# A graph network on one core: the picks read from PSUM in steps, one bias product, six and five gathered tiles in turn

## What was changed

Four things change. (1) `picked` is laid out by feature and then by candidate, so that the multiply reads PSUM in steps of 16 floats and the reduce reads neighbours in SBUF, where it read in steps of 16 floats. (2) GpSimd gathers six tiles in even chunks and five in odd ones; TensorE and VectorE pick eight and nine. (3) The picks have five banks, the fifth being the one in which ScalarE showed the window to VectorE; the window is now shown in a free part of the bank of `slot_sums`, and ScalarE copies the messages before the window. (4) The sums for the bias keep all 84 columns in each of four groups of partitions (the unwritten ones are zeroed once a pass), ScalarE copies 420 columns instead of 360, and one bias product takes the place of four.

```diff
@@ -22,7 +22,7 @@
 AC = NT * P
 W = 16
 
-POOL_T = (6, 6)
+POOL_T = (6, 5)
 PE_MAX = CH - min(POOL_T)
 POOL_MAX = max(POOL_T)
 PAIRS = (PE_MAX + 1) // 2
@@ -39,7 +39,6 @@
 EW = ECH * HIDDEN
 QW = WIN * 4
 TW = CH * QW
-XC = -(-CH // 4) * WIN
 XW = CH * WIN * FEAT
 MLP_T = 6
 MLP_ROWS = 1 + MLP_T * EDGE_FEAT
@@ -77,13 +76,13 @@
         hidden_ring = [carve(CW) for s in range(4)]
         key_row = [carve(EC // 2).bitcast(f16) for s in range(4)]
         key_hot = [carve(KEYS * EC // 2).bitcast(bf16) for s in range(2)]
-        picked = carve(PE_MAX * FEAT * LOWS).rearrange("p (j b f) -> p j b f", f=FEAT, b=LOWS)
+        picked = carve(PE_MAX * FEAT * LOWS).rearrange("p (j f b) -> p j f b", f=FEAT, b=LOWS)
         xsrc_rows = [carve((CH + 1) * FEAT) for s in range(4)]
         xsrc = [row.rearrange("p (j f) -> p j f", f=FEAT) for row in xsrc_rows]
         window_all = carve(CHUNKS * SLOTS)
         low_hot = carve(CHUNKS * PE_MAX * (LOWS + 1) // 2).bitcast(bf16).rearrange("p (j b) -> p j b", b=LOWS + 1)
         window = [carve(SLOTS) for s in range(2)]
-        sums_sb = [carve(TW + XC) for s in range(2)]
+        sums_sb = [carve(TW + SLOTS) for s in range(2)]
         msg_sb = [carve(SLOTS) for s in range(2)]
         slots_sb = [carve(FEAT, SLOTS) for s in range(2)]
         place = [carve(SPAN, SLOTS) for s in range(2)]
@@ -146,7 +145,7 @@
         bih = sb("bih", [P, GATES])
         bhh = sb("bhh", [P, GATES])
         w2q = sb("w2q", [P, 4, HIDDEN])
-        b2_rows = sb("b2_rows", [P, 4, HIDDEN])
+        b2_rows = sb("b2_rows", [P, HIDDEN])
         fold = sb("fold", [P, FEAT])
         iota = sb("iota", [P, SPAN])
         iota_h = sb("iota_h", [P, 2 * P], bf16)
@@ -173,7 +172,8 @@
         bank = [psum[i // 2][:, (i % 2) * 512:(i % 2) * 512 + 512] for i in range(8)]
         adj_sum = [bank[u][:, 0:LS * W].rearrange("p (l n) -> p l n", n=W) for u in range(PER)]
         mlp_bank, base_bank, xw_bank, count_bank = bank[4:6], bank[4:6], bank[6], bank[7]
-        sum_bank, window_bank, slot_bank, place_bank, pick_bank = *bank[0:4], bank[4:8]
+        sum_bank, slot_bank, place_bank, pick_bank = bank[0], bank[2], bank[3], bank[4:8] + bank[1:2]
+        window_shows = slot_bank[:, SPAN * 2:SPAN * 2 + SLOTS]
 
         tables = [None] + [nc.dram_tensor(f"table_dram{k}", [P, NT * FEAT], f32).ap() for k in range(1, 5)]
         rows = [None] + [t.rearrange("p (t f) -> (p t) f", f=FEAT) for t in tables[1:]]
@@ -469,13 +469,13 @@
                 if g > 0 or later(c, 1):
                     act.wait_ge(xwin_ready, c + g * CHUNKS)
                 act.wait_ge(window_copied, c + (1 + g * CHUNKS))
-                nc.scalar.activation(window_bank[:, 0:SLOTS], window[s], ACT.Copy).then_inc(window_shown, 1)
+                nc.scalar.activation(window_shows, window[s], ACT.Copy).then_inc(window_shown, 1)
 
             def copy_sums(g, c, s):
                 act.wait_ge(summed, c + (1 + g * CHUNKS))
                 if later(c, 2):
                     act.wait_ge(slotted, c + (g * CHUNKS - 1))
-                nc.scalar.activation(sums_sb[s], sum_bank[:, 0:TW + XC], ACT.Copy).then_inc(sums_copied, 1)
+                nc.scalar.activation(sums_sb[s], sum_bank[:, 0:TW + SLOTS], ACT.Copy).then_inc(sums_copied, 1)
 
             def copy_msg(g, c, s):
                 act.wait_ge(slotted, c + (1 + g * CHUNKS))
@@ -509,10 +509,10 @@
                             if later(c, 2):
                                 copy_slots(g, c - 2, s)
                             copy_sums(g, c, s)
+                            if later(c, 1):
+                                copy_msg(g, c - 1, 1 - s)
                             if within(c, 1):
                                 copy_window(g, c + 1, 1 - s)
-                            if later(c, 1):
-                                copy_msg(g, c - 1, 1 - s)
                         steps(act, step)
                         copy_slots(g, CHUNKS - 2, 0)
                         copy_msg(g, CHUNKS - 1, 1)
@@ -713,11 +713,11 @@
                     dve.wait_ge(pick_done, pairs_until(g, c) + (j // 2 + 1))
                     low = low_hot[:, ds(c * PE_MAX + j, m), 0:LOWS]
                     nc.vector.tensor_tensor(
-                        picked[:, j:j + m, :, :], pick_bank[j // 2][:, 0:m * LOWS * FEAT].rearrange("p (j b f) -> p j b f", j=m, f=FEAT),
-                        low.rearrange("p j (b o) -> p j b o", o=1).to_broadcast([P, m, LOWS, FEAT]), ALU.mult
+                        picked[:, j:j + m, :, :], pick_bank[j // 2][:, 0:m * LOWS * FEAT].rearrange("p (j b f) -> p j f b", j=m, f=FEAT),
+                        low.rearrange("p j (o b) -> p j o b", o=1).to_broadcast([P, m, FEAT, LOWS]), ALU.mult
                     ).then_inc(picked_low, pair_count(s, j))
                 dve.wait_ge(picked_low, pairs_until(g, c) + PAIRS)
-                nc.vector.tensor_reduce(xsrc[r][:, POOL_T[s]:CH, :], picked[:, 0:mine, :, :].rearrange("p j b f -> p j f b"), AX.X, ALU.add).then_inc(xsrc_ready, 1)
+                nc.vector.tensor_reduce(xsrc[r][:, POOL_T[s]:CH, :], picked[:, 0:mine, :, :], AX.X, ALU.add).then_inc(xsrc_ready, 1)
 
             def split(of, to, left, made, link):
                 link(nc.vector.tensor_copy(to(0), of))
@@ -741,7 +741,7 @@
                 nc.vector.tensor_tensor(
                     xwin[s].rearrange("p (j n i) -> p j n i", n=WIN, i=FEAT),
                     xsrc[r][:, 0:CH, :].rearrange("p j (o i) -> p j o i", o=1).to_broadcast([P, CH, WIN, FEAT]),
-                    window_bank[:, 0:SLOTS].rearrange("p (j n o) -> p j n o", n=WIN, o=1).to_broadcast([P, CH, WIN, FEAT]),
+                    window_shows.rearrange("p (j n o) -> p j n o", n=WIN, o=1).to_broadcast([P, CH, WIN, FEAT]),
                     ALU.mult).then_inc(xwin_ready, 1)
 
             def over_nodes(row, tiles):
@@ -791,6 +791,7 @@
                     split(table, lambda k: parts[:, k, :, :], z, parts_ready, link)
                     link(nc.vector.memset(acc, 0.0))
                     dve.wait_ge(gates_kept, g + 1)
+                    nc.vector.memset(sum_bank[:, TW:TW + SLOTS], 0.0)
                     link(nc.vector.tensor_tensor(gate_h, gate_h, over_nodes(bhh[:, :], NT), ALU.add))
                     link(nc.vector.tensor_tensor(gate_h[:, :, 0:32], gate_h[:, :, 0:32], over_nodes(bih[:, 0:32], NT), ALU.add))
                 with dve.If(general < 1):
@@ -1035,7 +1036,7 @@
                            hidden_ring[r][:, j * HIDDEN:(j + 1) * HIDDEN], win[:, :, q * 4:(q + 1) * 4],
                            start=True, stop=True, tile_position=(0, 32 * q))
                 for j in range(CH):
-                    q, at = j % 4, TW + j // 4 * WIN
+                    q, at = j % 4, TW + j * WIN
                     last = mm(sum_bank[q * 32:(q + 1) * 32, at:at + WIN], xsrc_rows[r][:, j * FEAT:(j + 2) * FEAT],
                               window[s][:, j * WIN:(j + 1) * WIN], start=True, stop=True, tile_position=(0, 32 * q))
                 last.then_inc(summed, 1)
@@ -1046,14 +1047,10 @@
                     pe.wait_ge(msg_copied, c + g * CHUNKS)
                 part = sums_sb[s][:, 0:TW].rearrange("p (m r) -> p r m", r=4)
                 for r in range(4):
-                    mm(slot_bank[r * 32:(r + 1) * 32, 0:SLOTS], w2q[:, r, :], part[:, r, :], start=True, stop=False,
+                    mm(slot_bank[r * 32:(r + 1) * 32, 0:SLOTS], w2q[:, r, :], part[:, r, :], start=True, stop=(r > 0),
                        tile_position=(0, 32 * r), skip_group_check=True)
-                for q in range(4):
-                    mine = len(range(q, CH, 4))
-                    to = slot_bank[q * 32:(q + 1) * 32, 0:SLOTS].rearrange("p (j n) -> p j n", n=WIN)[:, q:CH:4, :]
-                    last = mm(to, b2_rows[:, q, :], sums_sb[s][:, TW:TW + mine * WIN].rearrange("p (j n) -> p j n", n=WIN),
-                              start=False, stop=True, tile_position=(0, 32 * q), skip_group_check=True)
-                last.then_inc(slotted, 1)
+                mm(slot_bank[0:32, 0:SLOTS], b2_rows[:, :], sums_sb[s][:, TW:TW + SLOTS], start=False, stop=True,
+                   tile_position=(0, 0), skip_group_check=True).then_inc(slotted, 1)
 
             def turn_slots(g, c, s):
                 pe.wait_ge(msg_copied, c + (1 + g * CHUNKS))
```

More of the change, by code:

```diff
@@ L319, in _ @@
                      (slot_matrix, slot_in), (turned[:, :], xg_in), (gw1_blocks, gw1_in), (keys[:, :], keys_in),
-                     (gw2_blocks[:, :], gw2_in), (b2_rows[:, :, :], b2_four), (w2q[:, :, :], w2_four), (fold[:, :], fold_in),
+                     (gw2_blocks[:, :], gw2_in), (b2_rows[:, :], b2_four), (w2q[:, :, :], w2_four), (fold[:, :], fold_in),
                      (wih[:, :], wih_t),
@@ L1190 @@
     w2_four[:, :, :, 0:FEAT] = flat("L1_gnn_fnet_w2", (HIDDEN, 4, 4, FEAT)).transpose(1, 0, 2, 3)
-    b2_four = np.zeros((4, 32, 4, 32), np.float32)
+    b2_four = np.zeros((4, 32, 32), np.float32)
```

(4 more changed lines are left out.)

## The computation

```python
w = relu(edgefeats @ fnet_w1 + fnet_b1) @ fnet_w2 + fnet_b2      # 13 -> 32 -> 256 per edge
W = w.reshape(-1, 16, 16)
for _ in range(2):
    xj = hx[edge_src]                                            # a row of 16 for each edge
    m = einsum('ei,eio->eo', xj, W)
    agg = segment_sum(m, edge_dst) * inv_deg[:, None]
    hx = gru_cell(agg, hx, ...)
```

## The kernel as it stood

| | us |
|---|---|
| median of three runs | 1316.35 |
| profiled execution: its own time / its span | 1314.73 / 1312.9 |
| VectorE (DVE) busy, share of the span | 1187.6, 90% |
| TensorE matmuls (PE) busy, share | 1066.6, 81% |
| GpSimd (POOL) busy, share | 670.1, 51% |
| ScalarE (ACT) busy, share | 302.4, 23% |
| DVE / PE / POOL busy of the 200 us from 600 to 800 (first pass), granted clock 0.98 | 193.99 / 166.66 / 128.00 |
| DVE / PE / POOL busy of the 150 us from 1000 to 1150 (second pass), granted clock 1.00 | 149.32 / 136.00 / 113.99 |
| one step, first pass: starts of the reduce at 597.82, 605.91, 614.04 | 8.1 |
| one step, second pass: starts of the reduce at 1061.33, 1068.96, 1076.58 | 7.6 |

### Its profile

One profiled execution on the slowest core, in us unless ns is written; L12 is line 12 of the kernel. 1 busy time (PEld: TensorE's weight loads), 2 busy tenths in 40 slices (PEclk: granted clock), 3 DMA queues, 4 the chain that ended last, 5 costly groups with the idle time before them and its releaser, 6 DMA issues.

```text
span 1312.9 us, 66741 instructions
## 1 busy us (share of the span) xinstructions
PE 1066.6 (81%) x26926; PEld 949.2 (72%) x26927; DVE 1187.6 (90%) x1958; ACT 302.4 (23%) x878; POOL 670.1 (51%) x700
## 2 busy tenths in 40 slices
PE   2888888675898888888888885798999989989974
PEld 1556655574787877777877775587888888888874
DVE  8899999635999999999999994899999999999993
ACT  0767767300111111111111111111111111111111
POOL 0000000001777777777777750677777777777740
PEclk9999999786899999999999995899999999999995
DMA  2222222202233222322233210232322332322310
GB/s 65 76 93 90 86 93 90 87 16 77 54 70 68 66 66 66 66 66 67 68 70 67 72 39 24 67 81 62 78 66 68 80 66 66 78 70 66 78 17 8
DMA packets 76077, 87.16 MB, mean 66 GB/s; under 512 B 18439, under 2 KB 60512, under 8 KB 76000
## 3 DMA queue, kind: packets, MB, share of 16 engines
q1 hardware_dynamic: 53728, 80.28, 20.3%
q0 software_dynamic: 22272, 5.75, 5.6%
HBM read 71.35 MB, written 14.60 MB: 65 GB/s over the span
## 4 chain that ended last, share of the span: by engine, by line
DVE 35%; PE 23%; issue 12%; DVEq 5%; ACT 0%
PE psum L1017 12%; DVE arena L720 11%; DVE arena L715 9%; DVE arena L741 8%; PE psum L1034 4%; PE psum L1039 2%; PE psum L1158 2%; DVE arena L687 2%; DVEq L667 1%; PE psum L1049 1%; DVE arena L679 1%; DVEq L715 1%; DVE arena L732 1%; DVE arena L674 1%; DVE arena L693 1%
## 5 line engine op out<-in xcount | busy, mean ns | idle before, releaser
L428 POOL DMA_INDIRECT arena<-table_dram,arena x696 | 669.9, 962 | 597.2 <-DVE arena L679 369.5
L1017 PE MATMUL psum<-rings,arena 128*128 128x208 bf16 (+1 forms) x5568 | 511.3, 253 | 7.4 <-DVE arena L687 5.8
L1017 PEld LDWEIGHTS psum<-rings,arena 128*128 128x128 bf16 x5568 | 482.9, 99 | 22.1 <-issue 10.0
L720 DVE TENSOR_REDUCE arena<-arena 128x128 f32<-128x1664 f32 x116 | 346.4, 2986 | 4.0
L715 DVE TENSOR_TENSOR arena<-psum,arena 128x416 f32<-128x416 f32 x464 | 242.0, 578 | 12.0 <-PE psum L1017 8.0
L1034 PE MATMUL psum<-arena 128*32 128x24 f32 x12992 | 172.4, 193 | 82.0 <-DVE arena L741 70.4
L1034 PEld LDWEIGHTS psum<-arena 128*32 128x32 f32 x12992 | 145.2, 110 | 107.3 <-issue 94.5
L741 DVE TENSOR_TENSOR arena<-arena,psum 128x1344 f32<-128x1344 f32 x116 | 178.2, 1536 | 0.1
L456 ACT ACTIVATE arena<-psum 128x416 f32 x272 | 146.9, 540 | 63.0 <-ACT arena L456 39.9
L478 ACT ACTIVATE arena<-psum 128x360 f32<-128x360 f32 x116 | 54.8, 472 | 354.0 <-PE psum L1039 354.0
L490 ACT ACTIVATE arena<-psum 84x16 f32<-84x16 f32 x116 | 21.1, 181 | 430.0 <-PE psum L1063 430.0
(11 more groups left out here) (151 smaller groups left out, 782.0 us busy)
## 6 DMA issues: line engine op xcount, KB each, us to landing
arena<-keys_dram SPq DMA_DIRECT2D x116, 256.0 KB, 3.5
arena<-hidden_dram SPq DMA_DIRECT2D x116, 224.0 KB
hidden_dram<-fresh SPq DMA_DIRECT2D x68, 192.0 KB, 1.9
arena<-table_dram,arena POOLq DMA_INDIRECT x696
edges_sb<-in_edge_t SPq DMA_DIRECT2D x68, 78.0 KB
table_dram<-rings SPq DMA_DIRECT2D x4, 200.0 KB, 1.9
fresh<-in_dst SPq DMA_DIRECT2D x1, 408.0 KB
gidx<-in_src SPq DMA_DIRECT2D x1, 408.0 KB
```

The lines of the kernel that those rows point to most:

```text
L428: pool.indirect_dma_start(out=xsrc[r][:, j, :], out_offset=None, in_=rows[ph], in_offset=bass.IndirectOffsetOnAxis(ap=idx[r][:, j:j + 1], ...
L720: nc.vector.tensor_reduce(xsrc[r][:, POOL_T[s]:CH, :], picked[:, 0:mine, :, :].rearrange("p j b f -> p j f b"), AX.X, ALU.add).then_inc(xs ...
L1017: last = mm(pick_bank[j // 2][:, at:at + (t1 - t0) * FEAT], key_hot[s][:, a * EC + j * P:a * EC + (j + 1) * P], parts[:, k, t0:t1, :], sta ...
```

## Forecast, written ahead of the run

VectorE bounds the first pass, with TensorE and GpSimd almost full in the second; TensorE then becomes the limit. Gains of 35 us (first pass) and 13 us (second) take 48 us off 1316: 1268 us, range 1248 to 1290.

## On the chip

Change in run time: -4.6%.

The changed kernel takes 1256.86 us (median of four runs, 1254.72 to 1258.99) against 1317.38 us before (median of four): a ratio of 0.9539, 95% interval 0.951 to 0.9568, 60.5 us less. The profiled execution spans 1252.9 us.

The account below looks back on a forecast made before the run.

Parts of the forecast that it names:

- The main cause: VectorE's reduce of 1664 elements, reading neighbours at 1.04 ns each: 2986 ns to 1.9 us for eight tiles, 2.1 for nine.
- Reading PSUM with a stride costs VectorE nothing: VectorE's multiplies, now reading PSUM in steps of 16 floats, should keep their 0.52 us each.
- The strongest way to a slower kernel: VectorE's stepped multiply from PSUM pays 1.8 ns an element, 1.3 us more a step: about 1340 us; slower had chance 0.07.
- GpSimd would have been next: GpSimd's gathers: six need 7.5 us a step, 5.5 on average need 6.9, so it no longer limits.
- TensorE sets the second pass: TensorE becomes the second pass's limit at some 7.4 us a step, 0.22 us less over 58 steps: 13 us.
- The forecast's sum: TensorE's second-pass step: 7.6 us, less 0.4 lost, picks from 4.29 to 4.56, bias products giving back 0.1: some 7.4.
- One bias product saves TensorE 0.1 us a step: TensorE's bias: three products less give back about 0.1 us a step.
- TensorE as the limit of the first pass: TensorE limits the first pass too, at 7.5 us a step, with VectorE (need 7.3) close behind.
- 7.5 us a step in the first pass: First-pass step falls from 8.1 us by 0.6 us, over 58 steps 35 us.

## Afterwards

### Why the prediction was right, and where its size was off

The forecast was 1268 us, in a range of 1248 to 1290; 1256.9 was measured. A "step" below is the work on one chunk of 14 tiles, of which a pass has 58; the "picks" are TensorE's products that fetch source rows.

**The main cause, right.** The kernel was faster because VectorE's sum over the picked candidates reads neighbours in SBUF instead of every sixteenth float. The reduce of 1664 elements went from 2986 to 1886 ns, 1.1 us of a step of 8.1. With everything changed except this layout the kernel took 1360.6 us (one run), against 1256.9 with it; with the layout alone the old kernel took 1276.5 us against 1319.1.

**Reading PSUM with a stride costs VectorE nothing, right.** The forecast took this from an older reduce that reads PSUM by 16 floats at 654 ns for 480 elements. The multiply takes 581 ns for 416 elements with the stride, and took 578 without. The strongest way to a slower kernel, a multiply that pays 1.8 ns an element for its stride, did not come. The Trainium skill (SBUF — State Buffer, Door 1: The DMA port swizzle) gives SBUF lines of 16 bytes, says that each crossing to a new line costs something, and lets four fp32 be strided for free. The reduce that reads SBUF with a stride of 64 bytes agrees: 1.72 ns an element beside 1.04. The same note gives PSUM lines of 8 bytes and warns of stepped patterns, for matmuls; VectorE's reads here show no such cost.

**GpSimd would have been next, right.** A gather takes 0.94 us and the next follows 0.30 us later, so that six need 7.5 us a step. With six in every chunk the changed kernel took 1282.2 us, 25 us more than with six and five, and VectorE's widening waited for gathered rows (60 us in both passes). With six and five that wait is gone. So the two parts need each other: the six and five without the layout lose some 40 us, and the layout without them stops at 1276.5.

**TensorE sets the second pass, right, with some luck in the number.** The forecast was 7.4 us a step; 7.41 was measured. With a third of the picks' products left out it fell to 6.93 us and the kernel to 1228.6; there VectorE, 99.5% busy, holds the step, whose own need had been forecast as 6.8. The forecast's sum (7.6 us, less 0.4 of waiting, 0.27 more for half a tile, 0.1 less for the bias products) has two errors that cancel. The 0.1 us did not come, and the waiting, taken from one step, was larger: 13.8 us are listed in the 26 steps from 1000 to 1200 us before, 0.53 us a step.

**One bias product saves TensorE 0.1 us a step, wrong.** With the four products put back the steps were the same, 7.34 and 7.41 us, and the time 1260.0 us against 1256.9, within the spread. One product of 84 columns takes no less than four of 18 or 24, which lie in different column groups and overlap: from the first slot product to the first pick it is on average 0.79 us with one and 0.80 with four, most often 0.66 and 0.57. The Trainium skill (TensorE: Matmul & The Clock Gate, Part 3: Packing small matmuls — row/col tiling) says that products at different tile positions run concurrently in the array. The rows agree, as far as their modelled ends go: in the most frequent kind of step with four, all of them lie between 839.59 and 839.85 us, while the slot products run until 839.79.

**TensorE as the limit of the first pass, wrong, and with it the size.** 48 us were forecast and 60.5 came. The failing term is "7.5 us a step in the first pass". TensorE's need had been put at 7.4 us and VectorE's at 7.3, and 0.1 us was added because the two are nearly level. The measured step is 7.34 us: VectorE's need and nothing on top, for it stayed at 7.34 when a third of the picks' products was left out. So 46 us came out of the first pass instead of 35. The rest is the second pass, read before as 7.6 us from two steps while the whole pass gives 7.67: 15 us instead of 13. That TensorE's same work fits into 7.34 us in the first pass and takes 7.41 in the second comes from one step of 11.8 us near the end of the second, in which TensorE stood still for 2.66 us and then worked at a lower granted clock; the other 56 steps average 7.33 us. Why TensorE stood still there is open.

### What to carry to other kernels

When a small reduce over an inner axis is dear, look at the stride of its read: move the stride to an operand in PSUM, where this VectorE read it for free, and let the SBUF tile be written in the order in which it is read next. Before counting the gain of one engine, write down what each of the others needs for a step; here three stood within 0.4 us of each other in the second pass (some 7.6, 7.5 and 7.2 us), and the layout was worth 43 us alone and 104 us (against one run) with six and five gathers. Where two engines are both full, take work off one to learn which of them holds the step, since the chain of waits names only one. And read what a piece takes from many steps: one step gave TensorE's waiting as 0.4 us where 26 steps gave 0.53.

### What the runs showed that was not expected

Two engines at 97 and 98% busy ran beside each other with no loss: the first pass took 7.34 us a step with TensorE full and 7.34 with a third of its picks' products gone. And replacing four instructions by one moved nothing, since the four had overlapped.
